# Two cross-attention layers on one core: one written-out order per engine, and keys and values from split operands

## What was changed

The loop over steps and its tables go. Every engine gets one written-out list of calls, in which layer 0, attention and the MLP of different batches are mixed, and in which PE's list also has its waits for freed PSUM banks in it. Helpers that handled both pairs or both halves of a batch are cut in two: `energy(n, e)`, `energy_max(n, e)`, `scale_u(n, e)`, `turn_probs(n, i)`, `scores_shifted(n, i)`, `probs_normed(n, i)`. Each unit has a bank of its own choice (`KEYS_BANK`, `FC_BANK`, and so on) in place of FILL. The two norms get statistics tiles of their own. `proj_ready` becomes `gx_ready` and `u_ready`.

Keys and values become three float32r products. ACT's eviction of the turned context writes the high part, DVE's new `ctx_low` reads the bank again and writes the low part; `weight_high` (DVE) and `weight_low` (POOL) split `wk` and `wv`. These parts lie in the memory of `ff`, which the MLP fills later.

```diff
-        ctxT = sb("ctxT", [P, G, TOK])
+        ctxT = [ff[k][:, 0:G, :] for k in range(2)]
+        wk_parts = [ff[k][:, 2:3, :].rearrange("p o (g n) -> p (o g) n", g=G) for k in range(2)]
+        wv_parts = [ff[k][:, 3:4, :].rearrange("p o (g n) -> p (o g) n", g=G) for k in range(2)]
...
+        CTX_BANK, KEYS_BANK = [4, 7, 5, 7], [7, 6, 4, 4]
+        VALUES_BANK, QUERIES_BANK = [6, 7, 5, 4], [0, 7, 7, 5]
+        FC_BANK = [5, 1, 0, 7, 3, 0, 4, 5, 6, 4, 6, 0, 1, 5, 0, 6]
+        PROJECT_BANK = [0, 5, 3, 2, 7, 3, 1, 5]
...
+            def weight_low(s):
+                wait(pool, f"w{s}_hi", 1)
+                src, parts = (wk, wk_parts) if s == "k" else (wv, wv_parts)
+                pool.tensor_tensor(parts[1], src[:], parts[0].bitcast(F32), ALU.subtract).then_inc(S[f"w{s}_lo"], 1)
...
+            def ctx_low(h, i):
+                wait(dve, "ctx_ready", 2 * h + i + 1)
+                cols = slice(2 * i * P, 2 * (i + 1) * P)
+                dve.tensor_tensor(ctxT[1][:, :, cols].rearrange("p g (a t) -> p a g t", a=2),
+                                  bank(CTX_BANK[2 * h + i]).rearrange("p (a g t) -> p a g t", a=2, g=G),
+                                  ctxT[0][:, :, cols].bitcast(F32).rearrange("p g (a t) -> p a g t", a=2),
+                                  ALU.subtract).then_inc(S["ctx_lo"], 1)
+
+            def weight_high(s):
+                dve.wait_ge(w_loaded[s], 16)
+                src, parts = (wk, wk_parts) if s == "k" else (wv, wv_parts)
+                dve.tensor_copy(parts[0], src[:]).then_inc(S[f"w{s}_hi"], 1)
...
+            evict_gx(0); evict_wtbv(); evict_u(0); energy_max(0, 0); energy_max(0, 1); evict_gx(1); evict_u(1)
...
+            energy_max(4, 0); mix_normed(2); relu_in(2); energy_max(4, 1); evict_gx(5); high_part(1)
+            x1_mean_var(1); rowsum_inv(4, 0); rowsum_inv(4, 1); evict_u(5); energy_max(5, 0); mix_normed(3)
...
+            relu_in(6); scores_max(0); scores_shifted(0, 0); x1_mean_var(6); scores_shifted(0, 1)
+            sum_of_probs(0, 0); x1_norm(6); mix_normed(7); inverse_of_sum(0, 0); relu_in(7); scores_max(1)
...
+            hidden_mean_var(4); scores_max(7); scores_shifted(7, 0); scores_shifted(7, 1); sum_of_probs(6, 0)
...
+            def energy(n, e):
+                wait(pe, "gx_ready", n + 1)
+                landed(pe, y_loaded, n)
+                r = slice(e * C, (e + 1) * C)
+                for j in range(2):
+                    ins = mm(halfbank(ENERGY + e, j), ys[r, n, j * P:(j + 1) * P], gx[r, n % 2, :])
+                ins.then_inc(S["energy_made"], 1)
...
+            def make_keys(h, i):
+                wait(pe, "wk_lo", 1)
+                wait(pe, "ctx_lo", 2 * (h + 1))
+                for c in range(G):
+                    for a, b in ((0, 0), (0, 1), (1, 0)):
+                        ins = mm(bank(KEYS_BANK[2 * h + i]), wk_parts[a][:, c, i * P:(i + 1) * P], ctxT[b][:, c, :],
+                                 c == 0 and a + b == 0, c == G - 1 and a == 1)
+                ins.then_inc(S["keys_made"], 1)
...
+            proj(0); pe.wait_ge(wtbv_ready, 1); turn_ctx(0, 0); energy(0, 0); energy(0, 1)
+            wait(pe, "u_ready", 1); proj(1); turn_ctx(0, 1); wtx(0); wait(pe, "energy_exp", 2); energy(1, 0)
+            wait(pe, "u_ready", 2); proj(2); wait(pe, "energy_exp", 4); energy(1, 1); mix(0)
...
+            energy(5, 0); wait(pe, "relu_in", 3); wtx(3); wait(pe, "energy_exp", 20); energy(5, 1)
+            wait(pe, "u_ready", 6); proj(6); wait(pe, "mix_normed", 6); mix(4); turn_x1(0)
+            wait(pe, "energy_exp", 22); energy(6, 0); wait(pe, "relu_in", 4); turn_vec()
+            wait(pe, "energy_exp", 24); energy(6, 1); wait(pe, "u_ready", 7); proj(7); wait(pe, "x1t_ready", 2)
+            turn_x1(1); pe.wait_ge(vec_ready, 1); wtx(4); wait(pe, "mix_normed", 8); mix(5)
+            wait(pe, "energy_exp", 26); energy(7, 0); wait(pe, "energy_exp", 28); energy(7, 1)
+            wait(pe, "x1t_ready", 4); turn_x1(2); wait(pe, "ctx_lo", 2); make_keys(0, 0)
+            wait(pe, "x1t_ready", 6); turn_x1(3); wait(pe, "mix_normed", 10); mix(6); wait(pe, "relu_in", 5)
+            wtx(5); wait(pe, "x1t_ready", 8); make_keys(0, 1); wait(pe, "u_ready", 8); make_queries(0, 0)
...
+            wait(pe, "energy_exp", 32); wait(pe, "mix_normed", 14); scores(0); wait(pe, "x1t_ready", 10)
+            turn_x1(5); mix(7); wait(pe, "x1t_ready", 12); make_values(0, 0); wait(pe, "scores_shifted", 2)
...
+            wait(pe, "probst_ready", 12); fc(0); wait(pe, "scores_shifted", 16); fc(1); fc(2)
+            wait(pe, "hidf_ready", 8); fc(3); wait(pe, "values_ready", 16); turn_probs(6, 0)
+            wait(pe, "gelu_ready", 1); turn_probs(6, 1); fc(4); wait(pe, "gelu_ready", 4); turn_hidden(4); fc(5)
...
+            wait(pe, "hidf_ready", 12); turn_hidden(6); project(2); wait(pe, "hidf_ready", 14); turn_hidden(7)
+            project(3); wait(pe, "hidden_ready", 8); fc(8); fc(9); wait(pe, "gelu_ready", 9); fc(10)
...
```

More of the change, by code:

```diff
@@ L557, in _, with probs_exp, probs_turned @@
-            for m in range(M):
-                gelu(act, 1, ("fc", m))
+            def probs_exp(n, i):
+                wait(act, "scores_shifted", 2 * n + i + 1)
+                half = probs[:, n % 2, i * BANK:(i + 1) * BANK]
+                act.activation(half, half, ACT.Exp, scale=SCALE).then_inc(S["probs_exp"], 1)
+            def probs_turned(n, k):
+                wait(act, "probs_turned", 2 * n + k + 1)
+                wait(act, "heads_made", n)
+                half = prT[:, k * HP // 2:(k + 1) * HP // 2, :]
+                act.copy(half.rearrange("p a t -> p (a t)"), bank(PROBST + k)).then_inc(S["probst_ready"], 1)
@@ new lines, in heads_bias, with hidden_normed @@
+            def heads_bias(n):
+                wait(act, "heads_made", n + 1)
+                wait(act, "attn_made", n)
+                for g in range(G):
+                    identity(hdT[:, g, :], psum[:, HEADS, g * P:(g + 1) * P], col(V_B + g), 1.0, "heads_ready")
+            def hidden_normed(n):
+                wait(act, "hid_shift", n + 1)
+                wait(act, "hid_turned", n - 1)
+                act.activation(hn[:, n % 2, :], rows[:, n, :], ACT.Identity, bias=shift[:, n % 2, :],
+                               scale=rstd["hid"][:, n % 2, :]).then_inc(S["hid_normed"], 1)
@@ L608, in mix_normed @@
                 wait(dve, "colsum_inv", n + 1)
+                wait(dve, "relu_in", n)
                 for e in range(2):
@@ new lines, in fc @@
+            def fc(k):
+                h, i = k // M, k % M
+                wait(pe, "hid_lo", NH * (h + 1))
+                if k == 0:
+                    wait(pe, "part_lo", WPARTS // 2)
+                for c in range(G):
+                    for a, b in ((0, 0), (0, 1), (1, 0)):
+                        ins = mm(bank(FC_BANK[k]), wfc[a][:, c, i * P:(i + 1) * P],
+                                 hidT[b][:, c, h * TOK:(h + 1) * TOK], c == 0 and a + b == 0,
+                                 c == G - 1 and (a, b) == (1, 0))
+                ins.then_inc(S["fc_made"], 1)
@@ new lines, in project @@
+            def project(n):
+                h, i = n // NH, n % NH
+                if n == 0:
+                    wait(pe, "part_lo", WPARTS)
+                for m in range(M):
+                    if i == 0:
+                        wait(pe, "ff_lo", M * h + m + 1)
+                    for a, b in ((0, 0), (0, 1), (1, 0)):
+                        ins = mm(halfbank(PROJECT_BANK[n], 0), ff[a][:, m, i * P:(i + 1) * P], wpj[b][:, m, :],
+                                 m == 0 and a + b == 0, m == M - 1 and (a, b) == (1, 0))
+                ins.then_inc(S["mlp_made"], 1)
@@ new lines, in _ @@
+            wait(pe, "u_ready", 4); proj(4); wait(pe, "mix_normed", 2); mix(2); wait(pe, "energy_exp", 14)
+            energy(4, 0); wait(pe, "energy_exp", 16); energy(4, 1); wait(pe, "relu_in", 2); wtx(2)
+            wait(pe, "u_ready", 5); proj(5); wait(pe, "mix_normed", 4); mix(3); wait(pe, "energy_exp", 18)
+            energy(5, 0); wait(pe, "relu_in", 3); wtx(3); wait(pe, "energy_exp", 20); energy(5, 1)
+            wait(pe, "u_ready", 6); proj(6); wait(pe, "mix_normed", 6); mix(4); turn_x1(0)
@@ L1040 @@
+            wait(pe, "gelu_ready", 14); project(7)
 _OUT = ((16, 64, 256), "float32")
```

871 lines of the change are left out of this document (354 added, 517 removed).

## The program it belongs to

```python
# layer 0, on (channel 64) x (position 256)
x_q = einsum('oc,bcn->bno', w_qk, y); x_k = einsum('oc,bcn->bon', w_qk, x)
x_v = einsum('oc,bcn->bon', w_v, x) + b_v
attention = softmax(einsum('bnc,bcm->bnm', x_q, x_k), axis=-1)
attention = attention / (1e-07 + attention.sum(axis=1, keepdims=True))
x_r = einsum('bcn,bnm->bcm', x_v, attention)
x = x + relu(einsum('oc,bcn->bon', w_t, x - x_r) + b_t)
# layer 1, 64 queries and 64 keys of width 256, 16 heads of 16
q = layer_norm(x) @ q_w + q_b; k = ctx @ k_w + k_b; v = ctx @ v_w + v_b
out = softmax(where(mask, q k^T / 4, lowest)) v           # per head
hidden = out @ cproj_w + cproj_b + x
out = hidden + gelu(layer_norm(hidden) @ fc_w + fc_b) @ proj_w + proj_b
```

## Where the time went without the edit

| | |
|---|---|
| median of 3 runs | 171.35 us (170.21 to 192.36) |
| the profiled execution | 171.03 us |
| its span, first to last instruction | 169.2 us |
| mean granted TensorE clock | 0.968 |
| PE / DVE / ACT / POOL busy | 146.0 / 101.1 / 98.6 / 87.0 us |

### Profiler output for the unedited kernel

One profiled execution on the slowest core, in us unless ns is written; L12 is line 12 of the kernel. 1 busy time (PEld: TensorE's weight loads), 2 busy tenths in 40 slices (PEclk: granted clock), 3 DMA queues, 4 the chain that ended last, 5 costly groups with the idle time before them and its releaser, 6 DMA issues.

```text
span 169.2 us, 3520 instructions
## 1 busy us (share of the span) xinstructions
PE 146.0 (86%) x1260; PEld 111.3 (66%) x1260; DVE 101.1 (60%) x243; ACT 98.6 (58%) x242; POOL 87.0 (51%) x146
## 2 busy tenths in 40 slices
PE   7599999999986888197998665957999999999993
PEld 6365678788754264074675544645787999888993
DVE  2435525897975343990589797795678521488221
ACT  2017977789769755735778667966967333344000
POOL 8935617468888952572431976799361634000000
PEclk9969999999999999759999999999999999999999
DMA  1995320202101200000000000000000010000001
GB/s 50 344 326 175 66 62 0 66 0 62 43 25 62 62 0 0 0 6 0 0 4 6 0 4 0 4 0 0 4 0 0 4 61 32 31 0 6 31 31 62
DMA packets 6786, 6.89 MB, mean 41 GB/s; under 512 B 1044, under 2 KB 6194, under 8 KB 6770
## 3 DMA queue, kind: packets, MB, share of 16 engines
q1 hardware_dynamic: 5808, 5.85, 11.1%
q10 hardware_dynamic: 674, 0.56, 1.0%
q0 software_dynamic: 288, 0.27, 0.9%
HBM read 5.62 MB, written 1.05 MB: 39 GB/s over the span
## 4 chain that ended last, share of the span: by engine, by line
PE 57%; POOL 17%; DVE 9%; issue 7%; DMA 4%; ACT 3%; ACTq 1%; POOLq 0%
PE psum L784 53%; DMA ys<-in_ctx_dram 4%; POOL probs L381 4%; POOL us L344 3%; POOL rstd L308 2%; PE psum L1019 2%; POOL wfc_lo L320 2%; POOL wpj_lo L320 1%; DVE smax L738 1%; POOL hidT_lo L372 1%; POOL rows L325 1%; POOL rows L389 1%; DVE psums L625 1%; DVE probs L749 1%; DVE xn L641 1%
## 5 line engine op out<-in xcount | busy, mean ns | idle before, releaser
L381 POOL TENSOR_TENSOR probs<-probs,pinv 128x512 f32<-128x512 f32 x16 | 16.5, 1055 | 9.7 <-DVE pinv L630 9.7
L344 POOL TENSOR_SCALAR us<-uext,rinv 128x128 f32<-128x128 f32 x32 | 12.4, 399 | 13.9 <-DVE rinv L604 13.3
L784 PE MATMUL psum<-wpj_hi,ff_hi 128*128 128x256 f32 x64 | 18.3, 287 | 0.0
L784 PE MATMUL psum<-wpj_hi,ff_lo 128*128 128x256 f32 x64 | 18.1, 283 | 0.0
L784 PE MATMUL psum<-wpj_lo,ff_hi 128*128 128x256 f32 x64 | 18.1, 283 | 0.0
L398 ACT ACTIVATE ys<-psum,vec 128x512 f32<-128x512 f32 x16 | 10.9, 687 | 9.3 <-PE psum L784 9.2
L683 DVE TENSOR_REDUCE nmax<-psum 128x2 f32<-128x512 f32 x16 | 10.3, 685 | 9.9 <-PE psum L784 9.9
L784 PE MATMUL psum<-att,us 128*128 128x256 f32 x64 | 15.2, 381 | 0.7 <-POOL us L344 0.7
L625 DVE TENSOR_REDUCE psums<-probs 128x8 f32<-128x512 f32 x16 | 10.6, 660 | 8.5 <-ACT probs L540 8.3
L443 ACT ACTIVATE att<-psum,nmax 128x256 f32<-128x256 f32 x32 | 14.7, 471 | 0.3 <-DVE nmax L683 0.2
L784 PE MATMUL psum<-hidT_hi,wfc_hi 128*128 128x512 f32 x32 | 13.2, 414 | 1.1 <-POOL hidT_lo L372 1.1
(11 more groups left out here) (115 smaller groups left out, 367.6 us busy)
## 6 DMA issues: line engine op xcount, KB each, us to landing
wstage<-in_L_xattn_fc_w_dram SPq DMA_DIRECT2D x4, 256.0 KB, 5.2
wstage<-in_L_xattn_proj_w_dram SPq DMA_DIRECT2D x4, 256.0 KB, 2.7
out_dram<-rows SPq DMA_DIRECT2D x8, 128.0 KB, 1.7
ys<-in_ctx_dram SPq DMA_DIRECT2D x1, 512.0 KB, 6.3
rows<-in_x_dram SPq DMA_DIRECT2D x1, 512.0 KB, 7.4
ys<-in_ctx_dram ACTq DMA_DIRECT2D x1, 384.0 KB, 7.0
rows<-in_x_dram SPq DMA_DIRECT2D x1, 384.0 KB, 5.8
wk<-in_L_xattn_k_w_dram SPq DMA_DIRECT2D x1, 256.0 KB, 6.7
```

Of the source, the lines that this page charges most:

```text
L344: pool.tensor_scalar(us[:, n % 2, e, j, :], uext[:, n % 2, j, e * C:e * C + P], rinv[:, n % 2, e, j:j + 1], 1.0, ALU.mult, ALU.mult).then_ ...
L381: pool.tensor_tensor(half, half, pinv[:, n % 2, k].unsqueeze(2).broadcast_to([P, H // 2, C]), ALU.mult).then_inc(S["probs_ready"], 1)
L784: return pe.matmul(dst, lhsT, rhs, start=start, stop=stop)
```

## Measured

The kernel now needs 8.0% less time.

The changed kernel takes 157.14 us (median of four runs, 157.12 to 159.52); the kernel before took 172.35 beside it (four runs, 170.21 to 192.36). The ratio is 0.920, with a 95% interval of 0.913 to 0.927: 8% faster. Ratios are taken between fast executions alone, here three of 157.12 to 157.16 and two of 170.21 and 171.35. The forecast was 156.5, and the profiled execution took 157.12 with a span of 155.3, so 13.9 us of span are gone. Where they went is less simple than the total.

What follows compares the result with a forecast made beforehand. Idle PE in the first two stages was taken as the bound, the last being full. Scores at 55.0, maximum 1 later, attention 44.0, MLP 52.4, store 2.5 and 1.8 around gave 156.8, rounded to 156.5; own range 151 to 161.

Steps and rivals of the forecast that it cites:

- Split products: Keys and values units as one-pass matmuls: 1.44 us each instead of 1.78 and 1.73, saving 2.5 us of PE.
- `ctx_low` at 0.684: DVE's four new `ctx_low`, priced like the subtraction from PSUM at 0.684 us, bounds 0.417 and 1.27.
- First stage: Layer 0, first energies at 10.29 to first scores: scores at 53.7 to 57.1, taken as 55.0, instead of 64.38.
- Parted energies: Layer 0, batches 1, 5 and 6: two energies no longer side by side, adding 2.0 us, bounds 0 to 2.2.
- Second stage: Attention, first score maximum to last shifted scores: 44.0 us, between 38.5 (DVE's work without holes) and 49.4 (DVE's old 78%).
- the hand-over by halves: Attention: probabilities passed on half a batch at a time, one reason given for fewer waits; no size of its own.
- Third stage: MLP, last shifted scores to end of PE: 52.4 us, from PE's 50.51, a turn of probabilities and 1 us of waiting.
- the tail: Last result and its store after PE ends: 2.5 us, as before.
- the wait on GELU 4: MLP: PE waits for GELU 4 before hidden turn 4, 1 us, bounds 0 and 2.
- All holes fill: Rival for the whole kernel: attention without holes and no stall at GELU, 149.0 us; chance 0.17.
- The share of idle time: Rival: idle share stays as before, attention taking 49.4 us and the kernel 164.2; chance 0.17.
- The lower clock: Rival: attention runs at 1.2 GHz throughout, PE's work there taking 62 to 70 us, the kernel 178; chance 0.08.

Runs made afterwards that it cites:

- The early start: Changed kernel with the bias product, its wait and a context turn moved later, and the first half of `proj(0)` not waiting for value weights: 154.70 us median, ratio 0.894 to 0.907.

## Review

### Why the prediction was right, and where two errors met

The total, 156.5 against 157.14, was right, and in the main by the mechanism that it named: PE's idle time in the first two stages went (12.0 of the 13.9 us). That it came so close is in part luck, as its steps show one by one:

*Split products, 2.5 us of PE.* Too much by about 0.9. Three of the keys units save 0.3 as forecast and one 0.19; a values unit saves 0.02 to 0.21 instead of 0.29, since its first matmul takes 0.2 to 0.3 us to the next one and not 0.12. Four of each save some 1.6. (By the rule of the Trainium skill, FP8 and Floating Point Precision, TensorE Precision Notes, three passes in place of four would leave three quarters; here 1.47 of 1.78 and 1.52 to 1.71 of 1.73 are left, so the trace doesn't agree.) The step also took PE's time for the kernel's. Net of what pays for the products on DVE and POOL, 1.8 us of PE in attention were worth 1.0, two keys units before the first scores nothing, and in the old order all four pairs nothing.

*`ctx_low` at 0.684, from the nearest row.* The group of these instructions measures 0.678, and POOL's two subtractions 1.27 each: both right.

*First stage, first scores at 55.0.* They came at 58.17, past the 58 that the prediction itself had named as a sign of being wrong, and batch 7's energies at 46.43, not near 43. The step that failed is its first line, "From 10.29": it let the stage begin where it began before. The diff has the wait for `wtbv` and a context turn ahead of the first energies, and a cost of these was never put down. The early start measures it: 2.6 us, and 3.2 with the earlier load, which puts the first scores at 55.00. The length of the stage, 45.4 against a forecast of 44.7, was good, though not by its terms: see the next one.

*Parted energies, 2.0 for three pairs, bounds 0 to 2.2.* Mis-sized, and the bound too. Half a batch alone takes 1.05 us, as long as the pair, so three parted pairs add 3.1 to PE. (The Trainium skill, TensorE: Matmul & The Clock Gate, Part 3, has matmuls on separate rows of the array run at the same time; the trace agrees, with 1.07 for a pair and 1.05 for one.) But the term belonged at zero in the sum: joined again, the pairs gave back nothing, and in the trace PE waits for the exponential instead. Two wrong sizes lay in one term, and they did little harm together.

*Second stage, 44.0 from bounds of 38.5 and 49.4.* 41.4. DVE's term of 38.5 measured 37.8. The upper bound kept DVE's old share; the share came to 91%. PE's 39.0 is the highest of the three, where the prediction had about 35 and did not use it as a bound. The middle of two bounds was a choice without a mechanism. The one reason that was tried is the hand-over by halves, listed among several and not priced: its 6 us alone separate a stage of 41.4 from one of 47.4. What the others bring is not known.

*Third stage, 52.4, and the tail.* 52.1, and 2.55 from the last matmul to the end of the span, as forecast. Whether the 1 us put down for the wait on GELU 4 is spent there was not tried.

So 3.2 us too late at the first scores and 2.6 too early in attention nearly cancel. The total was better than its parts.

*The rivals.* All holes fill (149) failed at the start and in attention, where three engines are at 90% to 94% and none passes a load on whole. The share of idle time did not stay: 91% for DVE, not 78%. The lower clock did not come in attention, where it was looked for (1.00), though two changed orders show it there for a few us, the one with more sums on DVE and the one without the hand-over by halves (0.96 each). It stands at the head, where the first energies run at half speed, but not as something new: they took 2.09 us now and 1.82 before.

### What to carry to other kernels

In a written-out order look first at its first lines, because an order that is nearly full carries what is lost at the head to the end: here all of the 3.18 us by which batch 2 came earlier. A busy share of 99% doesn't prove that an engine sets the pace: give it work and take work away, stage by stage, and see what comes through. Look at the granted clock of each such run before its growth is put down to the work. When the value between two bounds has to be chosen, look for the wait that decides between them and read its size from the trace: here the time between two halves of one result, up to 3.8 us a batch.

### What the runs showed that was not expected

A cast on DVE can take more than twice as long beside POOL. Of the eight casts of MLP weights in the changed kernel six took 0.38 to 0.45 us, and two, begun while a subtraction of 1.27 us was under way on POOL, 1.20 and 1.04; DVE's and POOL's timelines:

```profile
30.87 1.20 DVE L697 CAST wfc_hi<-wstage 128x512 fp32r<-128x512 f32 x1
34.76 1.04 DVE L697 CAST wfc_hi<-wstage 128x512 fp32r<-128x512 f32 x1
47.17 0.41 DVE L697 CAST wfc_hi<-wstage 128x512 fp32r<-128x512 f32 x1
...
30.52 1.27 POOL L307 TENSOR_TENSOR ff_lo<-wk,ff_hi 128x512 fp32r<-128x512 f32 x1
...
34.26 1.26 POOL L312 TENSOR_TENSOR wfc_lo<-wstage,wfc_hi 128x512 fp32r<-128x512 f32 x1
```

Both long casts end 0.28 us after POOL's subtraction (32.07 against 31.79, 35.80 against 35.52), as if most of their work had waited for its end. (The Trainium skill, SBUF — State Buffer, SBUF: two separate sides, has POOL, and DVE in some of its modes, lock a shared pair of ports for a whole instruction while the other waits; these rows agree, with 0.28 us behind POOL's end both times.) The prediction took the length of an operation as the same wherever it stands.

The granted clock does not tell the whole of PE's speed. In the new order with float32 products the row of the clock shows 1.00 from 5 us on, and yet the first energies, at 12.98, take 2.09 us, as long as after the change, where the row shows 0.50. How long the slow spell lasts differs between executions: the energies of batch 2 come at 21.79, 21.86, 22.24, 22.59, 22.96 and 23.05 in six of these kernels with the same calls ahead of them on PE. The length of a known group of matmuls is the better gauge.
